# Batch-innermost layout for generated weights in a two-layer conditioned block

## What was changed

The two buffers of generated weights keep their size but hold the batch as the innermost dimension. The evictions write their output in the order in which they read `gen_ps`, in runs of 256 words (`WdT`) and 512 words (`WuT`); before, successive words of the output lay 128 words (`WdT`) or 256 words (`WuT`) apart. The matmuls of the second layer read the weights of one batch with a step of 32 words instead of contiguously.

```diff
-        WdT = sb("WdT", [P, KD, B, N])
-        WuT = sb("WuT", [P, B, D])
+        WdT = sb("WdT", [P, KD, N, B])
+        WuT = sb("WuT", [P, D, B])
...
             def weights_d(c):
...
-                    WdT[:, :, :, bass.ds(c * ND, ND)].rearrange("p k b n -> p k n b"),
+                    WdT[:, :, bass.ds(c * ND, ND), :],
...
             def weights_u(c):
...
-                    WuT[:, :, bass.ds(c * NU, NU)].rearrange("p b d -> p d b"),
+                    WuT[:, bass.ds(c * NU, NU), :],
...
             def l1_down(t):
...
-                                                WdT[:, k, t * BT + a, :], start=k == 0, stop=k == KD - 1)
+                                                WdT[:, k, :, t * BT + a], start=k == 0, stop=k == KD - 1)
...
             def l1_up(t):
...
-                                            WuT[:, t * BT + a, :], start=True, stop=True)
+                                            WuT[:, :, t * BT + a], start=True, stop=True)
```

## What the kernel has to compute

```python
# x (32, 64, 256), h_lang (32, 64), Wd (128, 256), Wu (256, 128)
x = layer0(x, cond)
dWd = ((h_lang @ Wdd.T + bdd) * 0.1).reshape(B, BN, D)
dWu = ((h_lang @ Wdu.T + bdu) * 0.1).reshape(B, D, BN)
Wd_b = Wd + dWd
Wu_b = Wu + dWu
down = relu(einsum('bld,bnd->bln', x, Wd_b) + bd)
up = einsum('bln,bdn->bld', down, Wu_b) + bu
return x + up
```

## Where the time went without the edit

| what | value |
|---|---|
| time, median of 3 runs | 227.62 us |
| span of the profiled execution | 226.0 us |
| TensorE matmul busy | 210.6 us (93%) |
| VectorE busy | 184.7 us (82%) |
| ScalarE busy | 77.2 us (34%) |
| chain that ended last | DVE 50%, PE 31%, issue 8%, DMA 5%, ACT 5% |
| TensorE and VectorE busy from 100 to 190 us (loop) | 85.35 and 81.37 us |
| TensorE and VectorE busy from 200 to 226 us (second layer) | 22.85 and 9.38 us |

### One profiled run, no edit

How to read it: one execution, slowest core, us unless ns; L and a number is a source line. 1 busy time by engine, 2 the same in 40 slices (tenths; PEclk the granted TensorE clock), 3 DMA queues, 4 the chain that set the end, 5 groups by cost and what they waited for, 6 DMA issues and landing times.

```text
span 226.0 us, 4300 instructions
## 1 busy us (share of the span) xinstructions
PE 210.6 (93%) x1421; PEld 172.7 (76%) x1421; DVE 184.7 (82%) x304; ACT 77.2 (34%) x168; POOL 29.9 (13%) x65
## 2 busy tenths in 40 slices
PE   6998998998989898989898989898989899999995
PEld 5887887887878787878787878787878787865662
DVE  2499899998999899989998999889898989874233
ACT  4137596813131312222222222222221222244352
POOL 2200540072010111101020202020201010110100
PEclk9999999999999999999999999999999999999999
DMA  5999944252616170708080807070706120207233
GB/s 164 346 353 377 346 107 166 45 187 40 195 28 204 21 211 9 223 1 231 0 232 0 232 0 222 11 213 19 207 25 171 61 46 3 46 1 125 83 100 118
DMA packets 38014, 29.20 MB, mean 129 GB/s; under 512 B 18420, under 2 KB 33652, under 8 KB 38004
## 3 DMA queue, kind: packets, MB, share of 16 engines
q1 hardware_dynamic: 37872, 29.04, 44.4%
q10 hardware_dynamic: 132, 0.03, 0.1%
HBM read 22.77 MB, written 2.10 MB: 110 GB/s over the span
## 4 chain that ended last, share of the span: by engine, by line
DVE 50%; PE 31%; issue 8%; DMA 5%; ACT 5%; DVEq 1%; SPq 1%
DVE tr_d L561 15%; PE gen_ps L814 12%; DVE amax L672 9%; DVE WuT L584 7%; DVE hid L594 6%; PE val_ps L781 4%; PE gate_ps L781 4%; DVE WdT L576 4%; ACT hT_hi L393 3%; DMA x1T<-in_L_cond_up_w 3%; DMA qT<-q 2%; DVE tr_u L571 2%; DVE upT_lo L612 2%; PE val_ps L904 2%; PE gate_ps L904 2%
## 5 line engine op out<-in xcount | busy, mean ns | idle before, releaser
L814 PEld LDWEIGHTS gen_ps<-cdiag,tr_d 128*128 128x128 f32 x256 | 29.8, 192 | 14.1 <-issue 14.1
L814 PE MATMUL gen_ps<-cdiag,tr_d 128*128 128x128 f32 x256 | 32.3, 279 | 8.1 <-DVE WuT L584 7.9
L411 ACT ACTIVATE hidr<-hid,istep 128x1024 f32<-128x1024 f32 x16 | 18.4, 1150 | 56.8 <-DVE istep L678 56.8
L825 PEld LDWEIGHTS gen_ps<-cdiag,tr_u 128*128 128x128 f32 x256 | 29.9, 192 | 5.5 <-issue 5.3
L561 DVE STREAM_TRANSPOSE tr_d<-nat_d 128x512 f32<-128x512 f32 x32 | 33.1, 1113 | 0.0
L825 PE MATMUL gen_ps<-cdiag,tr_u 128*128 128x128 f32 x256 | 32.2, 279 | 0.7 <-DVE WdT L576 0.3
L571 DVE STREAM_TRANSPOSE tr_u<-nat_u 128x512 f32<-128x512 f32 x32 | 32.8, 1102 | 0.0
L326 POOL TENSOR_TENSOR x_sb<-x,bu_sb 128x256 f32 (+1 forms) x16 | 11.8, 735 | 141.7 <-DVE x L605 141.7
L781 PE MATMUL gate_ps<-upT_hi,hT_hi 128*128 128x512 f32 x64 | 27.9, 436 | 0.0
L781 PE MATMUL val_ps<-upT_hi,hT_hi 128*128 128x512 f32 x64 | 25.5, 399 | 0.0
L781 PE MATMUL gate_ps<-upT_hi,hT_lo 128*128 128x512 f32 x64 | 25.5, 398 | 0.0
(11 more groups left out here) (112 smaller groups left out, 280.1 us busy)
## 6 DMA issues: line engine op xcount, KB each, us to landing
nat_d<-in_L_cond_Wdd SPq DMA_DIRECT2D x16, 512.0 KB, 3.4
nat_u<-in_L_cond_Wdu SPq DMA_DIRECT2D x16, 512.0 KB, 4.2
x1T<-in_L_cond_up_w SPq DMA_DIRECT2D x4, 512.0 KB, 7.7
out<-x_sb SPq DMA_DIRECT2D x16, 128.0 KB, 1.7
x_sb<-in_x SPq DMA_DIRECT2D x1, 1536.0 KB, 14.0
down_nat<-in_L_cond_down_w SPq DMA_DIRECT2D x1, 1024.0 KB, 9.1
x_sb<-in_x SPq DMA_DIRECT2D x2, 256.0 KB, 4.7
qT<-q SPq DMA_TRANSPOSE x16, 3.1
```

The costliest lines, as they stand in the source:

```text
L411: nc.scalar.activation(hidr[:, :], hid[:, :], ACT.Copy, scale=istep[:, :], bias=ROUND).then_inc(s_hidr, 1)
L814: last = nc.tensor.matmul(gen_ps[:, at:at + P], tr_d[:, k, q, kd * P:kd * P + P], cdiag[:, k, :, :].rearrange("p g b -> p (g b)"), start=k ...
L825: last = nc.tensor.matmul(gen_ps[:, q * P:q * P + P], tr_u[:, k, q, :], cdiag[:, k, :, :].rearrange("p g b -> p (g b)"), start=k == 0, sto ...
```

## Expected

The prediction took mostly VectorE to bound the loop over 16 tiles and TensorE the second layer. From 227.6 us, minus 5.5 for the WdT eviction, plus 14 for stepped reads, it forecast 236 us, range 221 to 252.

## Timing with the edit

Slower: a run takes 4.8% more time than it did.

The kernel became slower: 238.72 us median (238.21 to 239.41, 4 runs) against 227.66 us before (226.98 to 228.12, 4 runs), a ratio of 1.0484 with a 95% interval from 1.0452 to 1.0515. The profiled execution spans 237.4 us against 226.0, at a granted TensorE clock of 1.00 in both. That of the kernel after is the slowest of its four (239.41 us), so the spans lie 11.4 us apart where the medians lie 11.1 apart.

What follows compares the result with a forecast made beforehand.

Steps and rivals of the forecast that it cites:

- The bound: After the loop, TensorE was said to bound the second layer, its three steps following each other on the chain of waits.
- The evictions: In the loop, the stepped write was blamed for 1055 and 1054 ns; written in runs, each should fall to about 0.68 us.
- One saving of two: In the loop, the WuT eviction's 0.37 us was not to count, as VectorE's 0.35 us wait for hidr just grows.
- The size of the other saving: In the loop, the WdT eviction's 0.37 us was to shorten 15 tiles, 5.5 us in all.
- The price of the read: In the second layer, TensorE's stepped reads were to add 10 to 21 us over some 14 tiles, taken as 14 us.
- The sum: Whole kernel: 227.6 - 5.5 + 14 = 236 us.
- The two terms: The 5.5 us saved in the loop and the 14 us added in the second layer.
- The rival: In the second layer, slow fp32 columns were to make stepped reads cost nothing: kernel at 222 us; chance of faster 0.32.

## Review

### Why the prediction was right

The main cause of the slowdown is TensorE's stepped read of the generated weights in the second layer. It cost 15.7 us there, and the shorter evictions in the loop gave back only 4.3. With the reads alone made contiguous, on the same dense evictions, the kernel took 222.8 us instead of 238.7, and a tile of the second layer 1.28 us instead of 2.33.

*The bound.* It was said that TensorE's steps bound the second layer, one after the other. They still do: the chain of waits there has matmuls and no waits, 2.33 us a tile in place of 1.28.

*The evictions.* The stepped write was blamed for their 1.05 us, and not the broadcast operand. This held: written in runs, with the same broadcast operand, they take 0.68 and 0.69 us.

*One saving of two.* It was said that the `WuT` saving vanishes in VectorE's wait for `hidr`. It nearly does: with `WuT` alone in the new layout the loop takes 171.6 us, against 171.8 before, and the wait for `hidr` grew from 0.35 to 0.68 us in a tile.

*The size of the other saving.* The `WdT` eviction was to give 0.37 us in each of 15 tiles, 5.5 us. This term was set too high. From the first to the last of the 16 reductions `amax` the loop became 4.9 us shorter, 0.33 us for each of the 15 steps between them. The duration in a row is not the time an instruction keeps the next one waiting. One tile of the kernel before, and one after:

```profile
149.96 1.04 DVE L576 TENSOR_TENSOR WdT<-gen_ps,base_d 128x512 f32 x1
...
150.86 0.40 DVE L540 TENSOR_TENSOR hT<-t_ps,scaleT 128x256 f32<-128x256 f32 x1
```

```profile
147.21 0.67 DVE L576 TENSOR_TENSOR WdT<-gen_ps,base_d 128x512 f32 x1
...
147.81 0.41 DVE L540 TENSOR_TENSOR hT<-t_ps,scaleT 128x256 f32<-128x256 f32 x1
```

From the start of the eviction to that of `hT` it was 0.90 us and is 0.60, so 0.30 us is saved between the starts, 4.5 us in 15 tiles; with the 0.2 us of `WuT` that is 4.7 of the 4.9 us. In the profiles compared, the second layer begins 4.3 us earlier and not 4.9, because the first `amax` came 0.6 us later, at 27.2 us against 26.6. That is no part of the evictions' effect as far as the runs show: five other kernels in which both are dense had it at 26.2 to 27.1 us and took 166.8 to 167.0 us from there to the last.

*The price of the read.* No row showed a stepped read of TensorE, so its price was taken from VectorE's stepped write, 0.73 ns a word, which gave 10 to 21 us, and 14 us were chosen, 1.0 us for each of 14 tiles. The second layer lost 15.7 us. The loss of a tile came out as chosen, 15.7 / 16 = 0.98 us; the number of tiles was too small, since all 16 read with the step. That the price came so near is in part luck. Nothing singled out 14 between 10 and 21 us, and two deviations offset each other: two matmuls on different columns run wholly side by side, which alone would have put the loss at the low end, and a stepped word costs 0.9 to 1.0 ns more than a contiguous one, not 0.73. The 0.9 is 1.74 against 0.83 ns in one step of `l1_up`; the 1.0 is the 1.05 us that a tile lost in the chain, over the 1024 words that each half of the array reads in it.

*The sum.* 236 us was forecast and 238.7 measured; from the profile's own terms, 226.0 - 4.3 + 15.7 = 237.4 us. The two terms were off by 1.2 and 1.7 us, both to the same side, 2.9 us in all. The 2.7 us between forecast and measured time differ from that by rounding and because the terms come from one execution of each kernel and the times are medians.

*The rival.* TensorE was to take fp32 columns slowly enough to hide a stepped read. It does not: a column takes 0.83 ns when contiguous and 1.74 ns with the step of 32. Only a step of 2 words cost next to nothing: with it the 8 matmuls of `l1_down` took 0.46 us, contiguous 0.44. With a step of 4 the 4 matmuls of `l1_up` already took 1.04 us, contiguous 0.58.

The Trainium skill, "Advanced Engine Details and Errata", section "SBUF Cachelines", says that SBUF has lines of 16 bytes and that a line needs two hits at least to absorb the latency of an access. By that rule, steps of 2 fp32 words and runs of 2 or 4 should be free, and a step of 4 or 32 should pay; the runs agree but for small rests: 0.46 us (step of 2) and 0.50 us (runs of 2) where contiguous reads take 0.44, 0.58 us (runs of 4), 1.04 us (step of 4) and 1.07 us (step of 32) where they take 0.58. That the lines are the mechanism is not shown beyond this agreement. The Trainium skill, "SBUF — State Buffer", section "Door 1: The DMA port swizzle", calls steps of up to 4 fp32 words free. The step of 4 measured 1.04 us where contiguous reads take 0.58, so here the measurement decides.

### What to carry to other kernels

A layout that makes one engine's write dense can make another engine's read stepped; count which side stands on the path that sets the end, and how many words pass there. Look for an order in which both sides move at least two neighbouring words: TensorE's reads in runs of 4 words, 32 words apart, ran at full speed. What VectorE's write costs in such short runs was not run here; only writes of single words (1.05 us) and of runs of 256 or 512 (0.68 and 0.69 us) were. And before a saving is booked, look at what the engine waits for next, since a wait that already stands behind the instruction can take the saving up: of the 0.36 us that the `WuT` eviction became shorter in each tile, the loop over 16 tiles gained 0.2 us in all.

### What the runs showed of the hardware

The price of a stepped fp32 read has nearly its full height at a step of 4 words and hardly grows from there: 1.04 us for the `l1_up` step of a tile at 4 words, 1.07 at 32, and 0.58 contiguous. A step of 32 words is slightly dearer than one of 31 (664 against 644 ns for 256 columns). Two matmuls on different column halves of the array read their streams each at its own pace: a contiguous one took 379 ns beside a stepped one of up to 642 ns.
